# Attention of a Perceiver kernel in cycles of two groups, with the small steps of the row maximum on Pool and ACT

## The chip, the cores and the metric

The kernel runs on one core of one Trainium2 chip. The metric is the device time of one execution in microseconds (us), given as the median of several runs. All heads of both attention layers run on this one core.

## The reference

The reference is a Perceiver of two layers: 256 latent rows of width 256 attend to 4,096 context rows with 16 heads of width 16, and between the two attentions and behind them stand smaller stages (attention to one key, adapters, linear attention, experts). The change touches the two attentions alone:

```python
def _L0_xattn_ref(query, key, value, Wq, Wk, Wv, Wo, bo):
    ...
    q = (query @ Wq).reshape(b, nq, H, HD).transpose(0, 2, 1, 3)
    k = (key @ Wk).reshape(b, nk, H, HD).transpose(0, 2, 1, 3)
    v = (value @ Wv).reshape(b, nk, H, HD).transpose(0, 2, 1, 3)
    attn = jnp.einsum('bhqd,bhkd->bhqk', q, k) * SCALE
    attn = jax.nn.softmax(attn, axis=-1)
    x = jnp.einsum('bhqk,bhkd->bhqd', attn, v)
    x = x.transpose(0, 2, 1, 3).reshape(b, nq, H * HD)
    return x @ Wo + bo
...
x = x + _L0_xattn_ref(_layernorm(x, axis=-1), ctx_1024, ctx_1024, ...)
...
x = x + _L1_xattn_ref(_layernorm(x, axis=-1), ctx_1024, ctx_1024, ...)
```

## The kernel before

For each head, the 4,096 keys are cut into 16 pieces of scores (256 keys by 256 queries each, four bf16 matmuls to two pieces), which go in turn to two PSUM banks; ACT takes the exponential of a piece into one of four buffers `pbuf`, and two pieces make a group, of which there are 8 to a head. A group's values are one `mix`: eight float32 matmuls into four column tiles of PSUM. The maximum of each row is taken one to two heads ahead from coarser scores, in 8 units of two banks each (`maxima` on PE, `head_max` on DVE); it is then split in two bf16 parts and moved by PE (`shift`) into two extra rows of the stacked queries, so that the score matmuls subtract it. PE's program holds, for each group, two pieces of scores for the next group, one unit of maxima, and the values of this group; `total` (the sums over the four column tiles) stands in the third group of a head and `shift` in the sixth. A piece of scores waits until the piece two before it has been read by its exponential, and a unit of maxima until the unit two before it has been reduced. DVE does the reduction of the units, the split of the maximum, the copy of the shift and the division by the sums.

Of the kernel before, what the change touches and what calls it, by code (L numbers as in the profile page):

```python
# [14 lines left out]
T = 256  # L15
# [4 lines left out]
H = 16  # L20
# [16 lines left out]
SHIFT = ROWS  # L37
STACK = ROWS + 2
# [3 lines left out]
GROUPS = KT // GK  # L42
# [3 lines left out]
NBUF = 4  # L46
MAXW = 2 * BANK
NMAX = TT * (S // MAXW)
AHEAD = 5
QUAD = 32  # L50
EPS = 1e-5
NE = 8
# [16 lines left out]
def rounds(eng, count):  # L69

    yield 0
    with eng.Fori(1, count - 1) as i:
        yield i
    yield count - 1


def perceiver(nc: bass.Bass, a: dict, out: bass.AP):
    kscr = nc.dram_tensor("k_parts", [LAYERS, PARTS, D, S], BF16, kind="Internal").ap()
    qscr = nc.dram_tensor("q_parts", [PARTS, D, T], BF16, kind="Internal").ap()
    with ExitStack() as ctx:  # L80
# [9 lines left out]
        psum = ctx.enter_context(nc.psum_tensor("psum", [P, 8, 512], F32))  # L90
# [24 lines left out]
        zero_col = sb("zero_col", [P, DC])  # L115
# [462 lines left out]
        def _(pool):  # L578
# [23 lines left out]
            def stage_values(layer, it, u):  # L602
                head = 4 * it + u
                g = H * layer + head
                if not (isinstance(g, int) and g < 2):

                    pool.wait_ge(mixed, GROUPS * (g - 1))
                nc.gpsimd.tensor_copy(vst[:, u % 2, :, 0:HD],  # L608
                                      vall[layer][:, :, bass.ds(head * HD, HD)]).then_inc(v_staged, 1)

            def attention(layer):
                pool.wait_ge(v_sb, CT * CHUNKS)
                for it in rounds(pool, H // NBUF):
                    for u in range(NBUF):
                        stage_values(layer, it, u)

            for it in rounds(pool, CHUNKS // 2):
                for u in range(2):
# [33 lines left out]
        def _(act):  # L652
# [60 lines left out]
            def head(layer, it, u):  # L713
                first = isinstance(it, int) and it == 0 and u == 0
                g0 = H * layer + 4 * it + u
                for n in range(SCORES):
                    act.wait_ge(scored, SCORES * g0 + n + 1)
                    g = n // 2
                    if n % 2 == 0 and not (isinstance(g0, int) and GROUPS * g0 + g < NBUF):

                        act.wait_ge(mixed, GROUPS * g0 + g - NBUF + 1)
                    nc.scalar.activation(pbuf[:, g % NBUF, n % 2 * BANK:(n % 2 + 1) * BANK], bank(n % 2),  # L722
                                         ACT.Exp, scale=SCALE).then_inc(probs, 1)
                    if n == 1 and not first:
                        finish(g0 - 1)

            def finish(g0):
                act.wait_ge(mixed, GROUPS * (g0 + 1))
                if not (isinstance(g0, int) and g0 == 0):

                    act.wait_ge(o_ps, g0)
                nc.scalar.copy(osb[:], bank(6, T)).then_inc(o_sb, 1)

            def attention(layer):
                for it in rounds(act, H // NBUF):
                    for u in range(NBUF):
                        head(layer, it, u)
                finish(H * layer + H - 1)
                act.wait_ge(at_ps, layer + 1)
                nc.scalar.copy(aT[:].rearrange("p c n -> p (c n)"), bank(7)).then_inc(at_sb, 1)  # L740
# [145 lines left out]
        def _(dve):  # L886
# [131 lines left out]
            def head_max(g0, u, k):  # L1018

                dve.wait_ge(max_ps, NMAX * g0 + k + 1)  # L1020
                b = max_banks(k)
                nc.vector.tensor_reduce(mx[:, u % 2, k:k + 1], psum[:, b:b + 2, :].rearrange("p b n -> p (b n)"), AX.X,  # L1022
                                        ALU.max).then_inc(max_part, 1)

            def row_max(g0, u):

                b = u % 2
                dve.wait_ge(max_part, NMAX * (g0 + 1))
                nc.vector.tensor_reduce(mrow[:, b, :], mx[:, b, :].rearrange("p (t c) -> p t c", t=TT), AX.X,
                                        ALU.max).then_inc(max_all, 1)  # L1030

            def max_first_part(g0, u):

                b = u % 2
                dve.wait_ge(max_all, g0 + 1)
                nc.vector.tensor_copy(m12[:, b, :, 0], mrow[:, b, :]).then_inc(max_hi, 1)

            def max_second_part(g0, u):

                b = u % 2  # L1040
                dve.wait_ge(max_hi, g0 + 1)
                nc.vector.tensor_tensor(m12[:, b, :, 1], mrow[:, b, :], m12[:, b, :, 0],
                                        ALU.subtract).then_inc(max_split, 1)

            def stack_shift(g0, head):

                dve.wait_ge(shift_ps, g0 + 1)
                nc.vector.tensor_copy(qst[SHIFT:STACK, bass.ds(head, 1), :].squeeze(1),  # L1048
                                      psum[SHIFT:STACK, 7, 0:T]).then_inc(shift_sb, 1)

            def invert_sums(g0, u):

                dve.wait_ge(o_ps, g0 + 1)
                nc.vector.reciprocal(dinv[:, u % 2, :], mixed_values()[:, :, HD]).then_inc(den_inv, 1)
# [11 lines left out]
            def head(layer, it, u):  # L1066
                head = NBUF * it + u
                g0 = H * layer + head
                left = H - 1 - head if isinstance(it, int) else H

                first = isinstance(it, int) and head == 0
                if left >= 1:
                    for k in range(AHEAD, NMAX):
                        head_max(g0 + 1, u + 1, k)
                    row_max(g0 + 1, u + 1)
                    if not first:
                        invert_sums(g0 - 1, u + 1)
                if left >= 2:
                    head_max(g0 + 2, u, 0)
                if left >= 1:  # L1080
                    max_first_part(g0 + 1, u + 1)
                    if not first:
                        normalise(g0 - 1, u + 1, head - 1)
                    max_second_part(g0 + 1, u + 1)
                if left >= 2:
                    head_max(g0 + 2, u, 1)
                if left >= 1:
                    stack_shift(g0 + 1, head + 1)
                if left >= 2:
                    for k in range(2, AHEAD):  # L1090
                        head_max(g0 + 2, u, k)
                if left == 0:
                    invert_sums(g0 - 1, u + 1)
                    normalise(g0 - 1, u + 1, head - 1)

            def add_bias(b):

# [15 lines left out]
            def attention(layer):  # L1113
                for k in range(NMAX):
                    head_max(H * layer, 0, k)
                row_max(H * layer, 0)
                max_first_part(H * layer, 0)
                max_second_part(H * layer, 0)
                head_max(H * layer + 1, 1, 0)
                stack_shift(H * layer, 0)  # L1120
                for k in range(1, AHEAD):
                    head_max(H * layer + 1, 1, k)
                for it in rounds(dve, H // NBUF):
                    for u in range(NBUF):
                        head(layer, it, u)
                invert_sums(H * layer + H - 1, NBUF - 1)
                normalise(H * layer + H - 1, NBUF - 1, H - 1)
                residual(3 * layer + 1, (4, 5))
# [186 lines left out]
        def _(pe):  # L1315
# [182 lines left out]
            def attend(layer, it, u):  # L1498


                head = NBUF * it + u
                left = H - 1 - head if isinstance(it, int) else H
                first = isinstance(it, int) and head == 0
                ahead = [(it + (u + d) // NBUF, (u + d) % NBUF) for d in range(3)]
                for g in range(GROUPS):
                    for i in range(2):
                        if g < GROUPS - 1:
                            score(layer, it, u, 2 * (g + 1) + i)
                        elif left >= 1:
                            score(layer, *ahead[1], i)  # L1510
                    for n in (1 + 2 * g, 2 + 2 * g) if first and g < 4 else (AHEAD + g,):
                        d, k = 1 + n // NMAX, n % NMAX
                        if left >= d:
                            maxima(layer, *ahead[d], k)
                    if g == 2 and not first:
                        total(H * layer + head - 1)
                    if g == 5 and left >= 1:
                        shift(layer, *ahead[1])
                    mix(layer, it, u, g)

            def stack_queries(p):

# [12 lines left out]
            def attention(layer):  # L1535
# [23 lines left out]
                pe.wait_ge(ones_sent, 16 * NBUF)  # L1559

                pe.wait_ge(quads_zeroed, layer + 1)
                for n in range(2):
                    score(layer, 0, 0, n)
                for it in range(H // NBUF):
                    for u in range(NBUF):
# [250 lines left out]
```

## Time and profile before

| what | value |
|---|---|
| median of 3 runs | 751.67 us (749.48 to 752.16) |
| the profiled execution: time, span | 751.41 us, 749.7 us |
| PE busy | 673.3 us (90%) |
| DVE busy | 531.8 us (71%) |
| ACT busy | 423.5 us (56%) |
| POOL busy | 63.7 us (8%) |
| mean granted clock of PE | 0.941 |
| chain that ended last, by engine | PE 79%, DVE 9%, DMA 5%, ACT 3% |

Busy shares are averages over all stages. In a timeline, a line merges instructions of one kind that follow each other on an engine: its start, the time that they took from the first start to the last end, and how many they were. Matmuls overlap, so the pace of PE is read from start to start.

### The profile page before, as it was taken

What the parts mean: (1) busy time and instruction counts of PE and PEld (TensorE: products, weight loads), DVE (VectorE), ACT (ScalarE), POOL (GpSimd) and SP (SyncE); (2) the same over time, 40 slices, a digit from 0 to 9 for tenths busy, and PEclk for the clock granted to TensorE, in tenths of its full rate; (3) what the DMA queues carried; (4) which work ended last, traced back from release to release, by engine and by line L of the source; (5) the groups of instructions that cost most, each with busy time, mean ns of one, the idle gap of its engine ahead of it and who ended that gap; (6) DMA issues with size and microseconds to landing.
All of it is one profiled execution on the core that took longest, in us unless ns stands there. A gap on an engine that the chain in (4) does not pass through costs nothing.

```text
span 749.7 us, 14459 instructions
## 1 busy us (share of the span) xinstructions
PE 673.3 (90%) x5281; PEld 373.6 (50%) x5281; DVE 531.8 (71%) x836; ACT 423.5 (56%) x776; POOL 63.7 (8%) x84
## 2 busy tenths in 40 slices
PE   5979997699999999995967999999999949499997
PEld 4857884133333333333744333333334325289997
DVE  4854764598888888824447988888888344567774
ACT  3533542167777777780413577777777824246663
POOL 3211212000000000000000000000000060300000
PEclk9998998599999999996878999999999979789999
DMA  6396488936574646079121357566561020113440
GB/s 203 115 167 237 161 260 180 131 59 93 79 100 70 113 79 93 1 195 247 31 56 29 49 79 100 85 87 92 79 101 15 1 85 0 34 52 97 167 157 15
DMA packets 52899, 74.85 MB, mean 100 GB/s; under 512 B 15712, under 2 KB 41960, under 8 KB 49768
## 3 DMA queue, kind: packets, MB, share of 16 engines
q1 hardware_dynamic: 52840, 74.05, 47.5%
q8 instruction: 39, 0.64, 0.4%
q14 instruction: 20, 0.16, 0.1%
HBM read 60.19 MB, written 13.24 MB: 98 GB/s over the span
## 4 chain that ended last, share of the span: by engine, by line
PE 79%; DVE 9%; DMA 5%; ACT 3%; SPq 2%; issue 1%; POOL 0%; DVEq 0%; ACTq 0%
PE psum L1317 77%; DVE mx L1022 2%; DMA arena<-in_ctx 2%; DMA f_w<-k_parts 1%; PE psum L1336 1%; ACT pbuf L722 1%; SPq L476 1%; DVE pbuf L1149 1%; PE psum L1368 1%; DMA q_parts<-qsp 1%; DMA k_parts<-arena 0%; DVE x L1106 0%; SPq L483 0%; DVE rs L914 0%; SPq L509 0%
## 5 line engine op out<-in xcount | busy, mean ns | idle before, releaser
L722 ACT ACTIVATE pbuf<-psum 128x512 f32<-128x512 f32 x512 | 277.9, 595 | 123.8 <-PE psum L1317 123.0
L1022 DVE TENSOR_REDUCE mx<-psum 128x1 f32<-128x1024 f32 x256 | 306.1, 1221 | 47.5 <-PE psum L1317 45.2
L1317 PE MATMUL psum<-qst,arena 98*128 98x256 bf16 x1024 | 161.5, 279 | 4.1 <-DVE qst L1048 2.9
L1317 PE MATMUL psum<-pbuf,vst 128*17 128x256 f32 x2048 | 163.8, 388 | 0.3
L1317 PEld LDWEIGHTS psum<-qst,arena 98*128 98x128 bf16 x1024 | 69.0, 98 | 133.8 <-ACT pbuf L722 97.9
L1317 PE MATMUL psum<-arena,qst 64*128 64x512 bf16 (+1 forms) x272 | 106.8, 407 | 12.5 <-DMA f_w<-k_parts 5.0
L1317 PE MATMUL psum<-f_w,w_kv 64*128 64x512 bf16 x240 | 94.0, 395 | 0.0
L1317 PEld LDWEIGHTS psum<-arena,qst 64*128 64x128 bf16 (+1 forms) x272 | 24.8, 94 | 71.4 <-issue 62.2
L1317 PEld LDWEIGHTS psum<-pbuf,vst 128*17 128x17 f32 x2048 | 36.2, 95 | 47.9 <-issue 42.0
L608 POOL COPY vst<-values 128x512 f32<-128x512 f32 (+1 forms) x32 | 20.6, 644 | 446.5 <-PE psum L1317 443.9
L692 ACT ACTIVATE arena<-psum,zero_col 128x512 bf16<-128x512 f32 x16 | 11.0, 688 | 43.4 <-PE psum L1317 43.4
L953 DVE SCALAR_TENSOR_TENSOR pbuf<-psum,zero_col,arena 128x512 f32<-128x512 f32 x16 | 12.0, 750 | 27.7 <-ACT arena L692 27.7
L1317 PE MATMUL psum<-x_hi,expert_hi 128*128 128x256 f32 x144 | 30.6, 295 | 0.1
L1317 PE MATMUL psum<-x_hi,expert_lo 128*128 128x256 f32 x144 | 29.5, 287 | 0.0
L1317 PE MATMUL psum<-x_lo,expert_hi 128*128 128x256 f32 x144 | 29.5, 287 | 0.0
L1368 PE MATMUL psum<-ident,y 128*128 128x128 f32 x24 | 6.5, 421 | 24.2 <-DVE y L925 24.2
L622 POOL TENSOR_TENSOR arena<-pbuf,arena 128x512 bf16<-128x512 f32 x16 | 18.6, 1170 | 90.5 <-ACT arena L699 90.5
L1048 DVE CAST qst<-psum 2x256 bf16<-2x256 f32 (+1 forms) x32 | 13.8, 430 | 17.3 <-PE psum L1317 17.1
L657 ACT COPY hT<-psum 128x256 f32<-128x256 f32 x10 | 3.6, 372 | 38.0 <-PE psum L1368 37.9
L1317 PEld LDWEIGHTS psum<-x_hi,expert_hi 128*128 128x128 f32 x144 | 23.0, 197 | 2.5 <-issue 2.5
L831 ACT ACTIVATE f_w<-psum 128x512 f32<-128x512 f32 x18 | 10.7, 597 | 23.8 <-PE psum L1317 23.8
L1336 PE MATMUL psum<-ident,arena 128*128 128x128 f32 x64 | 11.0, 330 | 14.7 <-DMA arena<-in_ctx 14.0
(198 smaller groups left out, 951.2 us busy)
## 6 DMA issues: line engine op xcount, KB each, us to landing
arena<-k_parts SPq DMA_DIRECT2D x192, 128.0 KB, 4.8
k_parts<-arena SPq DMA_DIRECT2D x16, 768.0 KB, 3.9
f_w<-k_parts SPq DMA_DIRECT2D x128, 64.0 KB, 5.4
arena<-in_ctx SPq DMA_DIRECT2D x8, 512.0 KB, 5.5
expert_raw<-in_L_ffn_gate_w SPq DMA_DIRECT2D x4, 512.0 KB, 3.9
expert_raw<-in_L_ffn_up_w SPq DMA_DIRECT2D x4, 512.0 KB, 4.7
expert_raw<-in_L_ffn_down_w SPq DMA_DIRECT2D x4, 512.0 KB, 5.7
pbuf<-in_L_ffn_gate_w SPq DMA_DIRECT2D x4, 512.0 KB, 4.3
```

The source lines that it names most:

```text
L476: sp.dma_start(kst[r * HD:(r + 1) * HD, u, :], src).then_inc(k_in[u], 16)
L608: nc.gpsimd.tensor_copy(vst[:, u % 2, :, 0:HD], vall[layer][:, :, bass.ds(head * HD, HD)]).then_inc(v_staged, 1)
L622: nc.gpsimd.tensor_tensor(k_out[:, u, k_row(1, 2, t), :], k_res[:, t, :], k_out[:, u, k_row(1, 1, t), :], ALU.subtract).then_inc(k_lo[1], 1)
L692: nc.scalar.activation(k_out[:, u, k_row(layer, 0, t), :], bank(2 + g % 3), ACT.Identity, bias=(bk if layer else zero_col)[:, t:t + 1]).th ...
L722: nc.scalar.activation(pbuf[:, g % NBUF, n % 2 * BANK:(n % 2 + 1) * BANK], bank(n % 2), ACT.Exp, scale=SCALE).then_inc(probs, 1)
L831: nc.scalar.activation(silu[:, u, :], bank(2 * u), ACT.Silu).then_inc(gated, 1)
L953: nc.vector.scalar_tensor_tensor(k_res[:, g % 2, :], bank(2 + g % 3), (bk if layer else zero_col)[:, t:t + 1], k_out[:, u, k_row(layer, 0, ...
L1022: nc.vector.tensor_reduce(mx[:, u % 2, k:k + 1], psum[:, b:b + 2, :].rearrange("p b n -> p (b n)"), AX.X, ALU.max).then_inc(max_part, 1)
L1048: nc.vector.tensor_copy(qst[SHIFT:STACK, bass.ds(head, 1), :].squeeze(1), psum[SHIFT:STACK, 7, 0:T]).then_inc(shift_sb, 1)
L1317: return nc.tensor.matmul(o, lhsT, rhs, start=start, stop=stop, **k)
L1336: last = nc.tensor.transpose(bank(c)[:, t * P:(t + 1) * P], ctx_n[:, u, t, c * P:(c + 1) * P], ident[:])
L1368: last = nc.tensor.transpose(bank(6 + t)[:, c * P:(c + 1) * P], y[:, t, c * P:(c + 1) * P], ident[:])
```

## The change

PE's program goes in cycles of two groups. A cycle holds two pieces of scores, two groups of values, two more pieces of scores, and two units of maxima. Four pieces of scores instead of two are made ahead of the first head. `total` stands in the second cycle and `shift` in the third, both between the first scores and the values. The split of the maximum moves from DVE to Pool (`split_max`), the copy of the shift from DVE to ACT (`stack_shift`, behind the 14th exponential of a head), and DVE's reductions run six units ahead into the next head instead of five. In the diff come Pool, ACT, DVE and PE in turn.

```diff
-AHEAD = 5
+AHEAD = 6
+UNITS_OF = (AHEAD, 8, 10, 12, 14)
+FIRST_UNITS = (1, 5, 8, 11, 14)
...
+            def split_max(g0, u):
+                b = u % 2
+                pool.wait_ge(max_all, g0 + 1)
+                nc.gpsimd.tensor_tensor(m12[:, b, :, 0], mrow[:, b, :], zero_col[:], ALU.add).then_inc(max_hi, 1)
+                pool.wait_ge(max_hi, g0 + 1)
+                nc.gpsimd.tensor_tensor(m12[:, b, :, 1], mrow[:, b, :], m12[:, b, :, 0],
+                                        ALU.subtract).then_inc(max_split, 1)
...
                         stage_values(layer, it, u)
+                        split_max(H * layer + 4 * it + u, u)
...
                     if n == 1 and not first:
                         finish(g0 - 1)
+                    if n == 13 and left >= 1:
+                        stack_shift(g0 + 1, 4 * it + u + 1)
+            def stack_shift(g0, head):
+                act.wait_ge(shift_ps, g0 + 1)
+                nc.scalar.copy(qst[SHIFT:STACK, bass.ds(head, 1), :].squeeze(1),
+                               psum[SHIFT:STACK, 7, 0:T]).then_inc(shift_sb, 1)
...
                     row_max(g0 + 1, u + 1)
-                    if not first:
-                        invert_sums(g0 - 1, u + 1)
-                if left >= 2:
-                    head_max(g0 + 2, u, 0)
-                if left >= 1:
-                    max_first_part(g0 + 1, u + 1)
-                    if not first:
-                        normalise(g0 - 1, u + 1, head - 1)
-                    max_second_part(g0 + 1, u + 1)
-                if left >= 2:
-                    head_max(g0 + 2, u, 1)
-                if left >= 1:
-                    stack_shift(g0 + 1, head + 1)
-                if left >= 2:
-                    for k in range(2, AHEAD):
-                        head_max(g0 + 2, u, k)
-                if left == 0:
+                if not first:
                     invert_sums(g0 - 1, u + 1)
                     normalise(g0 - 1, u + 1, head - 1)
+                if left >= 2:
+                    for k in range(AHEAD):
+                        head_max(g0 + 2, u, k)
...
-                for g in range(GROUPS):
+                def scores(g):
                     for i in range(2):
-                        if g < GROUPS - 1:
-                            score(layer, it, u, 2 * (g + 1) + i)
+                        if g < GROUPS:
+                            score(layer, it, u, 2 * g + i)
                         elif left >= 1:
-                            score(layer, *ahead[1], i)
-                    for n in (1 + 2 * g, 2 + 2 * g) if first and g < 4 else (AHEAD + g,):
+                            score(layer, *ahead[1], 2 * (g - GROUPS) + i)
+                units = FIRST_UNITS if first else UNITS_OF
+                for c in range(GROUPS // 2):
+                    scores(2 * c + 2)
+                    if c == 1 and not first:
+                        total(H * layer + head - 1)
+                    if c == 2 and left >= 1:
+                        shift(layer, *ahead[1])
+                    mix(layer, it, u, 2 * c)
+                    mix(layer, it, u, 2 * c + 1)
+                    scores(2 * c + 3)
+                    for n in range(*units[c:c + 2]):
                         d, k = 1 + n // NMAX, n % NMAX
                         if left >= d:
                             maxima(layer, *ahead[d], k)
-                    if g == 2 and not first:
-                        total(H * layer + head - 1)
-                    if g == 5 and left >= 1:
-                        shift(layer, *ahead[1])
-                    mix(layer, it, u, g)
...
-                for n in range(2):
+                for n in range(4):
                     score(layer, 0, 0, n)
```

## Rows read from the trace of the kernel before

**Rows 1.** Timeline, one group of a head in the first layer, PE and ACT:

```profile
306.25 0.61 PE L1317 MATMUL psum<-qst,arena 98*128 98x256 bf16 x4
306.68 1.09 ACT L722 ACTIVATE pbuf<-psum 128x512 f32<-128x512 f32 x2 [0.33 <-PE psum L1317]
...
306.79 0.39 PE L1317 MATMUL psum<-arena,qst 64*128 64x512 bf16 x1
...
307.11 0.63 PE L1317 MATMUL psum<-pbuf,vst 128*17 128x256 f32 x8
...
307.67 0.61 PE L1317 MATMUL psum<-qst,arena 98*128 98x256 bf16 x4
```

**Rows 2.** Timeline, the total of the head before and the values behind it:

```profile
308.54 0.62 PE L1317 MATMUL psum<-sel,osb 128*128 128x17 f32 x4
...
309.08 0.63 PE L1317 MATMUL psum<-pbuf,vst 128*17 128x256 f32 x8
```

**Rows 3.** Windows: stretch, busy PE, PEld, DVE, ACT, POOL (instructions), PE clock, DMA share, GB/s:

```profile
460.00:480.00 20.00, 20.00 (x200) 7.40 (x200) 17.37 (x23) 14.97 (x30) 1.23 (x2) 1.00 0.73 106
```

More of the change, by code:

```diff
@@ L715, in head @@
                 g0 = H * layer + 4 * it + u
+                left = H - 1 - (4 * it + u) if isinstance(it, int) else H
                 for n in range(SCORES):
@@ L734, in attention @@
             def attention(layer):
+                stack_shift(H * layer, 0)
                 for it in rounds(act, H // NBUF):
@@ L1028, in row_max @@
                 dve.wait_ge(max_part, NMAX * (g0 + 1))
+                if not (isinstance(g0, int) and g0 < 2):
+                    dve.wait_ge(max_split, g0 - 1)
                 nc.vector.tensor_reduce(mrow[:, b, :], mx[:, b, :].rearrange("p (t c) -> p t c", t=TT), AX.X,
                                         ALU.max).then_inc(max_all, 1)
[L1032 to L1049, printed above, removed]
             def invert_sums(g0, u):
@@ L1116, in attention @@
                 row_max(H * layer, 0)
-                max_first_part(H * layer, 0)
-                max_second_part(H * layer, 0)
                 head_max(H * layer + 1, 1, 0)
-                stack_shift(H * layer, 0)
                 for k in range(1, AHEAD):
```

## The prediction

> In the attentions PE never pauses: 20.00 of 20 us busy at full granted clock, DVE 17.37 and ACT 14.97 [rows 3]. What the change takes off DVE is therefore off the path. From start to start a group costs PE 0.54 us of scores, 0.32 of maxima and 0.56 of values, 1.42 in all, two groups 2.84 [rows 1]. I estimate that about 0.1 us of each block is the switch between kinds, since the second half of a block should run without it. A cycle has four blocks where two groups had six, so PE alone would need about 2.84 - 0.2 = 2.6 us.
>
> But the order also moves the wait for ACT. From the start of a block of scores to the end of its two exponentials are 1.52 us (306.25 to 307.77), and the second piece of the next block cannot start earlier. Before, this piece came 1.42 + 0.21 = 1.63 us after, just late enough. Now, from the second scores of a cycle, only the two maxima (0.32 + 0.21) lie between: PE gets there at 0.54 + 0.53 + 0.21 = 1.28 us and waits until about 1.57 (an estimate, with 0.05 for the semaphore). Behind it come its own 0.33 and two groups of values, 0.56 + 0.43, until the next second scores: 1.57 + 0.33 + 0.99 = 2.89 us a cycle against 2.84. The total (0.54 us [rows 2]) and the shift stay on PE's path as before. ACT's one added copy a head fits its idle time. So a head gains nothing and loses 4 x 0.05 = 0.2 us; 32 heads make 6 us, and the first head of each layer, with 13 units instead of 12, some 1 us.
>
> The strongest way to the other side: the exponentials release the second piece early enough that PE does not wait, and the saved switches count in full, 128 cycles of 0.2 us, which gives about 726 us.
>
> I predict 757 us, range 747 to 768; chances: faster by over 0.5% 0.17, within 0.5% 0.33, slower by over 0.5% 0.5.

## The result and the profile after

The changed kernel takes 776.30 us (median of 4 runs, 771.81 to 780.54) against 751.91 us for the kernel before (749.48 to 752.16). The ratio is 1.0336, with a 95% interval of 1.0277 to 1.0395: 24 us slower. The profiled execution took 774.21 us, its span is 772.5 us, 22.8 us more than before; the mean granted clock of PE fell from 0.941 to 0.920.

From the page of the changed kernel: the span, the busy times, and the chain that ended last, by engine.

```profile
span 772.5 us, 14519 instructions
...
PE 672.5 (87%) x5281; PEld 386.6 (50%) x5281; DVE 509.3 (66%) x740; ACT 435.7 (56%) x808; POOL 76.0 (10%) x148
...
PE 66%; ACT 11%; DVE 9%; issue 7%; DMA 4%; SPq 2%; POOL 0%; ACTq 0%; DVEq 0%
```

DVE lost 22.5 us of work, as the change wanted, and the time grew by about as much. The chain went from 79% on PE and 3% on ACT to 66% and 11%: PE now waits.

The cycle in a steady head, from the timelines of PE and ACT of the changed kernel (it answers [rows 1] and, in its last four lines, [rows 2]):

```profile
301.75 0.61 PE L1307 MATMUL psum<-qst,arena 98*128 98x256 bf16 x4
302.18 2.17 ACT L735 ACTIVATE pbuf<-psum 128x512 f32<-128x512 f32 x4
302.30 0.39 PE L1307 MATMUL psum<-arena,qst 64*128 64x512 bf16 x1
...
302.84 0.88 PE L1307 MATMUL psum<-qst,arena 98*128 98x256 bf16 x4
303.65 1.06 PE L1307 MATMUL psum<-pbuf,vst 128*17 128x256 f32 x16
304.64 0.61 PE L1307 MATMUL psum<-qst,arena 98*128 98x256 bf16 x4
...
305.72 0.88 PE L1307 MATMUL psum<-qst,arena 98*128 98x256 bf16 x4
306.44 0.52 PE L1307 MATMUL psum<-sel,osb 128*128 128x17 f32 x4
306.88 1.06 PE L1307 MATMUL psum<-pbuf,vst 128*17 128x256 f32 x16
307.87 0.61 PE L1307 MATMUL psum<-qst,arena 98*128 98x256 bf16 x4
```

This is head 12, counted from 0. From second scores to second scores are 2.89 us (301.75 to 304.64). The four matmuls of the first scores take 0.88 us where the second take 0.61: inside that block PE stops for the exponentials, which run four in a row (2.17 us). The window that answers to [rows 3] shows the same stop, PE no longer at 20.00:

```profile
460.00:480.00 20.00, 19.43 (x196) 8.23 (x198) 16.30 (x20) 15.41 (x30) 1.40 (x5) 1.00 0.52 74
```

Still, a steady head is hardly longer than before. Heads 4 to 11 run in the program's loop, and there a cycle is a little longer than in head 12: 2.96 us from 228.55 to 231.51 (head 6), with 2.25 us instead of 2.17 for four exponentials:

```profile
228.55 0.61 PE L1307 MATMUL psum<-qst,arena 98*128 98x256 bf16 x4
229.06 2.25 ACT L735 ACTIVATE pbuf<-psum 128x512 f32<-128x512 f32 x4
...
231.51 0.61 PE L1307 MATMUL psum<-qst,arena 98*128 98x256 bf16 x4
```

The copy of a head's values (`osb`) on ACT marks the end of each head. First the copies at the ends of heads 0, 1 and 15 of the first layer before, then those of heads 0, 1, 13 and 15 after:

```profile
160.77 0.37 ACT L732 COPY osb<-psum 128x256 f32<-128x256 f32 x1
172.76 0.37 ACT L732 COPY osb<-psum 128x256 f32<-128x256 f32 x1
337.64 0.37 ACT L732 COPY osb<-psum 128x256 f32<-128x256 f32 x1 [0.75 <-PE psum L1317]
```

```profile
167.17 0.37 ACT L753 COPY osb<-psum 128x256 f32<-128x256 f32 x1 [0.15 <-PE psum L1307]
180.36 0.37 ACT L753 COPY osb<-psum 128x256 f32<-128x256 f32 x1 [0.35 <-PE psum L1307]
325.81 0.37 ACT L753 COPY osb<-psum 128x256 f32<-128x256 f32 x1 [0.35 <-PE psum L1307]
348.96 0.37 ACT L753 COPY osb<-psum 128x256 f32<-128x256 f32 x1 [0.75 <-PE psum L1307]
```

With the starts of the first maxima and the first scores from PE's timelines, the attentions divide like this (us; first layer, second layer):

| stretch | before | after | difference |
|---|---|---|---|
| first maxima to first scores | 16.77, 12.22 | 15.16, 11.71 | -1.6, -0.5 |
| first scores to end of head 0 | 17.41, 17.42 | 25.57, 25.19 | +8.2, +7.8 |
| head 1 | 11.99, 11.99 | 13.19, 13.18 | +1.2, +1.2 |
| heads 2 to 13, twelve heads | 144.20, 144.20 | 145.45, 145.45 | +1.25, +1.25 |
| heads 14 and 15 | 20.68, 20.67 | 23.15, 23.10 | +2.5, +2.4 |

The differences add up to 23.6 us (the span grew by 22.8, so the other stages gave 0.8 back), and 18.3 of them lie in heads 0 and 1. The twelve heads are not alike: in both layers heads 2, 3, 12 and 13 take about 0.03 us less than before (11.96 against 11.99 for head 12), and heads 4 to 11 about 0.17 more (12.20 against 12.03 for most). In head 0 after (PE, with two lines of DVE):

```profile
147.04 1.03 PE L1307 MATMUL psum<-qst,arena 98*128 98x256 bf16 x4
148.01 0.60 PE L1307 MATMUL psum<-arena,qst 64*128 64x512 bf16 x1
...
148.41 0.63 PE L1307 MATMUL psum<-arena,qst 64*128 64x512 bf16 x1
148.66 4.62 DVE L1044 TENSOR_REDUCE mx<-psum 128x1 f32<-128x1024 f32 x4 [6.64 <-PE psum L1307]
149.94 0.61 PE L1307 MATMUL psum<-arena,qst 64*128 64x512 bf16 x1 [0.90 <-DVE mx L1044]
...
151.07 0.60 PE L1307 MATMUL psum<-arena,qst 64*128 64x512 bf16 x1 [0.53 <-DVE mx L1044]
...
156.04 3.49 DVE L1044 TENSOR_REDUCE mx<-psum 128x1 f32<-128x1024 f32 x3 [2.77 <-PE psum L1307]
...
160.33 0.27 PE L1307 MATMUL psum<-neg_ident,m 128*2 128x128 bf16 x1 [1.43 <-POOL m L619]
...
165.19 0.39 PE L1307 MATMUL psum<-arena,qst 64*128 64x512 bf16 x1 [1.11 <-DVE mx L1044]
```

DVE first stands idle for 6.64 us, until the maxima come four at once; then PE stands idle while DVE reduces them, about 1.16 us each (4.62 us for four), and for the split of the maximum behind the last of them. The same block of four score matmuls takes 1.03 us here and 0.61 in a steady head. The windows tell why: the granted clock, third number from the end, is 0.50 until about 163.5 us (1.2 of 2.4 GHz), 21.9 us after the first scores, while in the kernel before it had risen at about 149.6 us, 6.2 us after them. First two windows of before, then three of after:

```profile
148.00:152.00 4.00, 3.49 (x28) 1.06 (x29) 3.43 (x4) 2.17 (x4) 0.00 (x0) 0.78 0.08 26
152.00:156.00 4.00, 3.46 (x40) 1.29 (x38) 3.96 (x5) 1.78 (x4) 0.00 (x0) 1.00 0.01 4
```

```profile
148.00:152.00 4.00, 2.58 (x11) 0.62 (x11) 3.34 (x3) 0.77 (x2) 0.00 (x0) 0.50 0.27 50
156.00:160.00 4.00, 2.00 (x8) 0.54 (x6) 3.65 (x4) 1.23 (x3) 0.20 (x1) 0.50 0.00 0
160.00:164.00 4.00, 3.67 (x26) 1.52 (x26) 0.09 (x1) 1.38 (x3) 0.20 (x1) 0.54 0.00 0
```

### The profile page after: what moved, and what is told of

Its sections match the earlier page's. It is cut to its first block, busy times and chain, and to the rows that moved or that the text cites. A ratio compares the mean times of both kernels' runs of the same rounds, so it can differ in the third digit from the quotient of the medians.

```text
span 772.5 us, 14519 instructions
## 1 busy us (share of the span) xinstructions
PE 672.5 (87%) x5281; PEld 386.6 (50%) x5281; DVE 509.3 (66%) x740; ACT 435.7 (56%) x808; POOL 76.0 (10%) x148
## 4 chain that ended last, share of the span: by engine, by line
PE 66%; ACT 11%; DVE 9%; issue 7%; DMA 4%; SPq 2%; POOL 0%; ACTq 0%; DVEq 0%
PE psum L1307 64%; ACT pbuf L735 9%; DVE mx L1044 3%; DMA arena<-in_ctx 2%; DMA f_w<-k_parts 1%; PE psum L1326 1%; DVE pbuf L1139 1%; SPq L478 1%; PE psum L1358 1%; DMA q_parts<-qsp 1%; DMA k_parts<-arena 0%; SPq L485 0%; DVE rs L935 0%; SPq L511 0%; SPq L418 0%
## 5 line engine op out<-in xcount | busy, mean ns | idle before, releaser
L1044 DVE TENSOR_REDUCE mx<-psum 128x1 f32<-128x1024 f32 x256 | 300.8, 1219 | 96.9 <-PE psum L1307 96.9
L1307 PE MATMUL psum<-qst,arena 98*128 98x256 bf16 x1024 | 182.3, 283 | 18.5 <-ACT pbuf L735 6.0
L1307 PE MATMUL psum<-pbuf,vst 128*17 128x256 f32 x2048 | 143.2, 393 | 0.8 <-ACT pbuf L735 0.8
L1307 PE MATMUL psum<-arena,qst 64*128 64x512 bf16 (+1 forms) x272 | 89.3, 408 | 18.5 <-DVE mx L1044 11.0
L1307 PE MATMUL psum<-f_w,w_kv 64*128 64x512 bf16 x240 | 76.5, 395 | 0.0
L1307 PEld LDWEIGHTS psum<-pbuf,vst 128*17 128x17 f32 x2048 | 54.4, 98 | 39.9 <-issue 16.2
L1307 PEld LDWEIGHTS psum<-arena,qst 64*128 64x128 bf16 (+1 forms) x272 | 16.4, 96 | 59.0 <-DVE mx L1044 40.6
L617 POOL TENSOR_TENSOR m<-mrow,zero_col 128x2 bf16<-128x2 f32 x32 | 6.3, 198 | 297.4 <-DVE mrow L1054 297.4
L1060 DVE RECIPROCAL dinv<-psum 128x2 f32<-128x2 f32 x32 | 5.1, 160 | 34.4 <-PE psum L1307 34.4
L745 ACT CAST qst<-psum 2x256 bf16<-2x256 f32 (+1 forms) x32 | 11.7, 365 | 24.0 <-PE psum L1307 23.3
```

The costliest lines, as they stand in the source:

```text
L745: nc.scalar.copy(qst[SHIFT:STACK, bass.ds(head, 1), :].squeeze(1), psum[SHIFT:STACK, 7, 0:T]).then_inc(shift_sb, 1)
L1307: return nc.tensor.matmul(o, lhsT, rhs, start=start, stop=stop, **k)
```

## The experiments

The theory after the two traces: the first head of each layer is the cause, through its maxima in lumps of 4, 3, 3 and 3, which stop PE and keep its clock low. The rivals: the cycle's order itself, and the steps moved to Pool and ACT.

**The first head in the order of before.**

```diff
+                if first:
+                    for g in range(GROUPS):
+                        scores(g + 1)
+                        for n in (1 + 2 * g, 2 + 2 * g) if g < 4 else (AHEAD - 1 + g,):
+                            d, k = 1 + n // NMAX, n % NMAX
+                            maxima(layer, *ahead[d], k)
+                        if g == 5:
+                            shift(layer, *ahead[1])
+                        mix(layer, it, u, g)
+                    scores(GROUPS + 1)
+                    maxima(layer, *ahead[2], AHEAD - 1)
+                    return
...
-                for n in range(4):
+                for n in range(2):
                     score(layer, 0, 0, n)
```

> The changed kernel, but the first head of each layer goes in the order of before (groups of one, its units of maxima two to a group at first, two pieces of scores ahead instead of four); all other heads and the steps on Pool and ACT stay as changed. Theory A, the first head is the main cause (by the traces heads 0 and 1 of a layer take 8.0 + 1.2 us more than before): the time falls by about 18 us to 755 to 761 us, and the clock rises at its start as early as before. Theory B, the loss lies in the cycles of the other heads or in the steps on Pool and ACT: the time stays above 770 us.

Measured: 757.88 us (754.34 to 759.74; before 751.06), a ratio of 1.0097 (1.0070 to 1.0123). 18.4 us came back. Head 0 took 17.64 and 17.51 us, head 1 11.95. In its windows the clock rises as in the kernel before:

```profile
148.00:152.00 4.00, 3.82 (x30) 1.20 (x30) 3.88 (x4) 1.77 (x4) 0.00 (x0) 0.83 0.06 20
152.00:156.00 4.00, 3.42 (x39) 1.40 (x40) 3.97 (x6) 2.18 (x5) 0.40 (x2) 1.00 0.01 4
```

Heads 0 and 1 hold three quarters of the loss; theory B falls.

**The pauses of the first head filled.** The added matmuls go to a part of PSUM that nobody reads then.

```diff
+                def busy(count):
+                    for _ in range(count):
+                        mm(psum[0:ROWS, 7, T:2 * T], neg_ident[0:ROWS, 0:ROWS], qst[0:ROWS, 0, :])
...
+                    if c == 2 and first:
+                        busy(8)
                     if c == 2 and left >= 1:
                         shift(layer, *ahead[1])
...
+                        if first and n in (3, 4, 7, 10, 13):
+                            busy(4)
                         if left >= d:
                             maxima(layer, *ahead[d], k)
```

> The changed kernel with added matmuls, whose results nobody reads, in the first head of each layer alone, ahead of the maxima and of the shift where PE stands still. Theory A1, within the first head the low clock costs as much as the waits, and the clock is kept low by these pauses: the clock rises near 150 us instead of 163.5, and although PE has more to do the time falls by 5 to 9 us, to about 767 to 771 us. Theory A2, the waits for DVE and Pool alone set the pace of the first head: the time stays within 2 us of 776 or grows.

Measured: 767.43 us (761.50 to 769.94), ratio 1.0227 (1.0190 to 1.0263), 8.9 us less than the changed kernel although PE does more. Head 0 took 21.70 and 21.69 us (25.57 and 25.19 without the added matmuls, 17.41 before), head 1 13.19 as in the changed kernel. In the second layer the clock rises where the first pause had been:

```profile
416.12 0.63 PE L1307 MATMUL psum<-arena,qst 64*128 64x512 bf16 x1
...
416.69 0.90 PE L1307 MATMUL psum<-qst,neg_ident 96*96 96x256 bf16 x4
417.65 0.39 PE L1307 MATMUL psum<-arena,qst 64*128 64x512 bf16 x1
...
418.79 0.39 PE L1307 MATMUL psum<-arena,qst 64*128 64x512 bf16 x1 [0.17 <-DVE mx L1044]
```

The maxima take 0.63 us ahead of the added matmuls and 0.39 behind them. In the first layer of this trace the clock had risen 0.5 us ahead of the first added matmul, behind the same blocks after which it stayed low in the changed kernel; that layer's gain is therefore no proof. By the second layer, some 3.5 us a layer are the low clock, and the 4.3 us that remain against before (21.7 - 17.4) are the waits for DVE and Pool at full clock, seen or covered by the added matmuls.

The traces of all runs together say more of the clock. Twelve first heads have no lump of three or four units whose pauses were left open: both layers of the kernel before, of this run and of the runs with the first head in the order of before (two of them), with the maxima spread, and with the small steps alone. In each the clock was at 1.00 within 9 us of the first scores and stayed there until the head's end. Four have such lumps, in the changed kernel and in the run with halved exponentials; there it was at 1.00 for good only 21 to 27 us after the first scores, and in three of the four it had risen before and fallen again.

**The maxima of the first head spread,** one behind each block, with the scores and values still in cycles.

```diff
+                if first:
+                    def unit(n):
+                        maxima(layer, *ahead[1 + n // NMAX], n % NMAX)
+                    for c, (a, b, d, e) in enumerate(((1, 2, 3, 4), (5, 6, 7, 8), (0, 9, 10, 11), (0, 12, 0, 13))):
+                        scores(2 * c + 2)
+                        if a:
+                            unit(a)
+                        if c == 2:
+                            shift(layer, *ahead[1])
+                        mix(layer, it, u, 2 * c)
+                        unit(b)
+                        mix(layer, it, u, 2 * c + 1)
+                        if d:
+                            unit(d)
+                        scores(2 * c + 3)
+                        unit(e)
+                    return
```

> The changed kernel, but in the first head of each layer the units of maxima are spread over the cycle, one behind each block of scores or values, instead of 4, 3, 3, 3 behind the second scores; the order of scores and values stays that of cycles. Theory C, the bunched units are the cause (DVE starves, then PE stands still for DVE, and the clock stays low): most of the 18 us comes back, 757 to 764 us. Theory D, the cycles' order of scores and values itself is what is slow in the first head: little comes back, 770 us or more.

Measured: 761.82 us (758.09 to 764.19), ratio 1.0124 (1.0083 to 1.0166): 14.5 us came back. Head 0 took 19.53 and 19.12 us, head 1 11.96. Most of the loss is thus the lumps and not the order of scores and values; the 2.1 and 1.7 us that a first head still loses hold a wait for the split maximum of 0.73 us in the first layer and 0.68 in the second.

**The small steps alone,** in the kernel before: the split of the maximum on Pool and the copy of the shift on ACT, as in the change; PE's order as before.

```diff
-                    max_first_part(g0 + 1, u + 1)
...
-                    max_second_part(g0 + 1, u + 1)
...
-                    stack_shift(g0 + 1, head + 1)
...
+                        split_max(H * layer + 4 * it + u, u)
...
+                    if n == 13 and left >= 1:
+                        stack_shift(g0 + 1, 4 * it + u + 1)
```

> The kernel before with one part of the change alone: the split of the maximum on Pool and the copy of the shift on ACT; PE's order stays that of before. Theory A: these steps are off the path except ahead of the first scores of a layer, where the traces show 1.6 and 0.5 us won; the time is 749 to 752 us. Theory E, Pool's slow answers delay the shift in each head: slower than 754 us.

Measured: 752.04 us (747.00 to 755.07, 10 runs; before 751.06), ratio 1.0004 (0.9983 to 1.0025): no difference within 0.25%.

**The last two heads in groups too,** with the first head as in the first experiment.

```diff
+                if left <= 1:
+                    for g in range(GROUPS):
+                        if g == 0:
+                            for k in range(AHEAD, NMAX):
+                                if left >= 1:
+                                    maxima(layer, *ahead[1], k)
+                        if g == 2:
+                            total(H * layer + head - 1)
+                        if g == 5 and left >= 1:
+                            shift(layer, *ahead[1])
+                        mix(layer, it, u, g)
+                        scores(g + 2)
+                    return
```

> The changed kernel with the first head of each layer in the order of before (as in the earlier run that did this alone, 757.9 us) and also the last two heads of each layer in groups of one, where hardly any maxima are left; the 13 heads between go in cycles, and the steps stay on Pool and ACT. Theory A, cycles lose where no maxima stand between the second scores and the next first scores, since ACT then sets the pace and PE waits for it once a cycle (heads 14 and 15 took 2.45 us more than before in each layer): about 753 us, 750 to 755. Theory B, those heads are slower for another reason (the split or the copy of the shift off DVE): the time stays at 757 to 760 us.

Measured: 760.12 us (759.60 to 762.03; before 750.14), ratio 1.0142 (1.0119 to 1.0165): both forecasts missed, and for a reason that this edit brought in. Head 15 fell from 11.1 to 9.70 us, as long as before. But head 14 grew from 12.0 to 15.98 us: the two units of maxima that are made in it now follow at once upon the two of the cycle before, so that four stand in a row. PE's timeline, then two windows:

```profile
316.00 0.38 PE L1307 MATMUL psum<-arena,qst 64*128 64x512 bf16 x1
...
317.49 0.39 PE L1307 MATMUL psum<-arena,qst 64*128 64x512 bf16 x1 [1.11 <-DVE mx L1044]
...
318.62 0.39 PE L1307 MATMUL psum<-arena,qst 64*128 64x512 bf16 x1 [0.74 <-DVE mx L1044]
...
319.49 0.85 PE L1307 MATMUL psum<-qst,arena 98*128 98x256 bf16 x4
320.27 1.06 PE L1307 MATMUL psum<-pbuf,vst 128*17 128x256 f32 x8
```

```profile
315.00:318.00 3.00, 1.77 (x18) 0.52 (x10) 2.48 (x3) 1.45 (x4) 0.61 (x1) 1.00 0.01 3
321.00:324.00 3.00, 3.00 (x21) 1.69 (x18) 0.38 (x3) 1.12 (x3) 0.40 (x2) 0.50 0.61 206
```

Two pauses of 1.11 and 0.74 us, and behind them the clock falls to 0.50 and a group of values takes 1.06 us instead of 0.63. The lump of four makes PE stop at the end of a layer as it does at its start, and the low clock goes with it.

**The exponentials over half their columns,** in the changed kernel; the other half of the probabilities is not computed, so part of the softmax is left out.

```diff
-                    nc.scalar.activation(pbuf[:, g % NBUF, n % 2 * BANK:(n % 2 + 1) * BANK], bank(n % 2),
+                    nc.scalar.activation(pbuf[:, g % NBUF, n % 2 * BANK:n % 2 * BANK + BANK // 2], bank(n % 2, BANK // 2),
                                          ACT.Exp, scale=SCALE).then_inc(probs, 1)
```

> The changed kernel with each exponential over 256 of its 512 columns; the other half of the probabilities is left as it was, so that part of the softmax is left out. Theory A, in the steady heads the cycle of 2.88 us is ACT's (the first scores of a cycle wait for the exponentials of the second scores of the cycle before), and PE alone would need about 2.6 us: a steady head falls from 12.1 to 10.9 to 11.3 us, the whole to about 750 us. Theory F, nothing is saved by batching, and PE's own work fills the cycle: a steady head stays within 0.2 us of 12.1.

Measured in a single run: 736.51 us (before 750.14), 39.8 us under the changed kernel; heads 2 to 13 take 10.90 us on average instead of 12.12, and a cycle 2.61 us (291.10 to 293.71):

```profile
291.10 0.61 PE L1307 MATMUL psum<-qst,arena 98*128 98x256 bf16 x4
291.64 1.06 PE L1307 MATMUL psum<-pbuf,vst 128*17 128x256 f32 x16
292.63 0.61 PE L1307 MATMUL psum<-qst,arena 98*128 98x256 bf16 x4
...
293.71 0.61 PE L1307 MATMUL psum<-qst,arena 98*128 98x256 bf16 x4
```

The first scores take 0.61 us again: without ACT in its way PE needs 2.61 us for a cycle, and what keeps the changed kernel at 2.89 is the wait for the exponentials. The whole fell further than the 750 us expected, since the last two heads fell too: in the first layer head 14 took 10.60 us (12.02 in the changed kernel, 10.98 before) and head 15 took 9.42 (11.13 and 9.70).

## Why the prediction named the right side and too small a loss

The change puts PE's work of an attention into cycles of two groups and moves the split of the maximum to Pool and the copy of the shift to ACT. The kernel went from 751.91 to 776.30 us; the forecast was 757 us, at most 768. Its terms, 6 us for the heads and some 1 us for the first ones, added to 751.67 give about 759; for the 2 us between it gave no reason.

**The main cause of the 24 us is the first head of each layer.** There 13 units of maxima have to be made, and the change sets them behind the second scores of the cycles in lumps of 4, 3, 3 and 3. DVE reduces a unit in about 1.16 us and PE can be only two units ahead, so DVE starves before a lump (6.64 us before the first) and PE stops inside it (in the first layer 0.90 and 0.53 us in the first lump, 0.90 in the second, 1.11 in the third), and once for the split maximum (1.43 us in the first layer, 2.08 in the second). PE's clock is low from the first scores of a layer or just behind them. In the first layer it stayed at 1.2 GHz until 21.9 us after them, where it had risen after 6.2 us in the kernel before; in the second it rose 15 us after them, fell again behind the stop of 2.08 us and rose for good at 21 us, where it had risen after 7. In the first and second layer, head 0 took 8.2 and 7.8 us longer and head 1, into which the last lump reaches, 1.2 us in each: 18.3 us. With the first head alone put back into groups of one, the kernel took 757.88 us; with its maxima only spread over the cycle, 761.82.

**The step that failed** was the price of that first head: "some 1 us" for 13 units instead of 12. The two heads 0 lost 15.9 us, and the two heads 1 another 2.4. The forecast counted the units and did not ask where they stand. In the diff the lumps can be read off (1, 5, 8, 11, 14), and at about 1.16 us a unit with two buffers a lump of four must stop PE. Its premise was that PE never pauses in the attentions and runs at the full clock. That was read from 20 us in the middle of a layer; at a layer's start it did not hold even before the change, when the clock was 0.78 and PE busy for 3.49 of 4 us from 148 to 152 us, and head 0 took 17.4 us where a later one took 12.0. That stops there also go with a low clock was not in the forecast at all. With the stops filled by matmuls whose results nobody reads, the first head took 21.7 us instead of 25.2 to 25.6, and 17.4 before: nearly half of its loss is the low clock (this split rests on the second layer, where the rise follows the added matmuls), the rest the waits. That the open stops hold the clock down is borne out by all traces: in twelve first heads without such lumps (both layers of the kernel before and of five runs) it was at 1.00 within 9 us of the first scores and stayed, in four with them for good only after 21 to 27 us.

**The steady cycle came out as forecast, the loss for a head did not.** The step: PE alone would need 2.6 us for a cycle instead of 2.84, since a cycle has four blocks instead of six, but its first scores must wait for the exponentials of the second scores before them, which makes 2.89. Measured were 2.89 us in the heads outside the program's loop, and 2.61 with the exponentials halved, where heads 2 to 13 fell from 12.12 to 10.90 us on average. So the batching does save 0.23 us, about 0.115 for each switch, and ACT takes it back. The saving can be read in the changed kernel itself: two groups of values take 0.99 us (303.65 to 304.64) where they took 2 x 0.56, and two units of maxima 0.54 (302.30 to 302.84) where they took 2 x 0.32. The Trainium skill, page "TensorEngine Tiling (Array Packing)", Key Properties, says that a change of the tiling mode drains the engine; values (128 rows by 17 columns), maxima (64 by 128) and scores (98 by 128) differ in their tiles, and the 0.115 us would fit that; no run here separates a drain from other costs of a switch. The loss for a head was put at 0.2 us and was 0.10 on average (145.45 against 144.20 us for twelve), and that it came near is partly luck, as two errors offset each other. The forecast left the total at its old cost of 0.54 us, but in a cycle it costs 0.34 (3.23 against 2.89), which cancels the loss: the four heads outside the loop took about 0.03 us less than before. The eight heads in the loop took about 0.17 more. There four exponentials take 2.25 us instead of 2.17 and cycles without the total 2.96 to 3.04 (225.59 to 228.55, 234.75 to 237.79); that 0.08 the forecast did not have, and why the exponentials follow each other more slowly in the loop stays open.

**The last two heads were mis-sized.** They were put at 0.2 us each like the rest, and lost 2.5 and 2.4 us in the two layers. There hardly any maxima are left, and in the kernel before the groups of the last head did not take 1.42 us but about 1.2, with six exponentials back to back on ACT:

```profile
328.19 3.57 ACT L722 ACTIVATE pbuf<-psum 128x512 f32<-128x512 f32 x6
```

The cycle stays near 2.9 us, as PE waits 0.47 us for an exponential ahead of the first scores:

```profile
332.93 0.88 PE L1307 MATMUL psum<-qst,arena 98*128 98x256 bf16 x4 [0.47 <-ACT pbuf L735]
```

With groups of one put back, head 15 took 9.70 us instead of 11.1, as before the change. In head 14 that edit made a lump of four maxima, which cost more than it won. Head 14 of the changed kernel holds two such waits, of 0.47 us (332.93) and 0.56 (335.98), and took 12.0 us against 10.98 before; with the exponentials halved it took 10.60. So there too the loss is laid to the wait for ACT.

**The steps on Pool and ACT are off the path,** as forecast: alone in the kernel before they give 752.04 us against 751.06, a ratio of 0.9983 to 1.0025. In the changed kernel the first scores of the layers come 1.6 and 0.5 us sooner after the first maxima. Of this 1.0 and 0.5 us are these steps, as ACT copies the shift at once and DVE had first reduced another unit (from the last unit of maxima ahead of the first scores to these 1.46 and 2.91 us instead of 2.48 and 3.43, and the same 1.46 and 2.91 with the steps alone); the other 0.6 in the first layer is a shorter wait for a DMA (4.43 us instead of 5.02). Nothing else is seen to come of DVE's relief of 22.5 us.

## What to carry to other kernels

Price the first and the last turn of a pipelined loop by themselves: where each unit stands against the engine that consumes it, not only how many there are, and at which clock the stretch begins. Batching like blocks saves PE its switches only if the engine that feeds it gets the same slack back; with two buffers, look for the shortest distance between two dependent blocks in the new order, since that is where the wait appears. A lump of units longer than the buffers makes both engines wait in turn, and if PE is one of them, the stretch behind it may run at half clock too.

## What the runs showed of the hardware that was not expected

Short pauses were in some places, and not in others, followed by the low clock of PE. With the last two heads in groups of one, pauses of 1.11 and 0.74 us fell in a stretch that was granted 1.00; then the clock was 0.50 from 321 to 324 us, and the head took 15.98 us instead of 12.0. With the exponentials halved, the same two pauses stand in the first lump of both layers, and both times the clock fell from 1.00 to 0.50 behind them. In the second layer of the changed kernel it was 1.00 from 434 to 436 us, and 0.50 from 438 to 440, behind a pause of 2.08 us. But two single pauses of 1.11 us, which end at 165.19 and 169.30 us in the first layer of the changed kernel, left it at 1.00:

```profile
164.00:168.00 4.00, 2.89 (x32) 1.19 (x30) 3.39 (x3) 1.98 (x6) 0.61 (x1) 1.00 0.91 141
168.00:172.00 4.00, 2.89 (x32) 1.20 (x30) 3.48 (x3) 2.06 (x5) 0.00 (x0) 1.00 0.97 121
```

So the length of a single pause does not tell what follows. The Trainium skill, page "TensorE: Matmul & The Clock Gate", section "What's actually happening", has the low level as the default, which activity releases, and adds that the same kernel gets through a different number of slow matmuls from run to run. The traces agree in one place: 6.4 us after the first scores of the first layer, behind the same blocks and ahead of the first difference between the two programs, the clock rose in the run with filled pauses and stayed low in the changed kernel.
